# A two-layer kernel on eight cores: another order in the front, at the key norms and for the block maxima

### Which function is being tuned?

```python
mod = t @ Wm + bm                       # 6 shift, scale and gate vectors
y = y + gate_a * s5(_ln(y) * (1 + scale_a) + shift_a)    # scan over tokens
y_norm = _ln(y) * (1 + scale_c) + shift_c                # t @ Wc + bc
y_mod = y_norm * (1 + scale_ff) + shift_ff
x = y + gate_ff * (gelu(y_mod @ W1 + b1) @ W2 + b2)
...
x_mod = _rms(x) * (1.0 + scale_msa) + shift_msa
q, k, v = jnp.split(x_mod @ qkv_w, 3, axis=-1)
q, k = _rope(_rms(q, lnq_w), _rms(k, lnk_w), pos)
attn = softmax(q k^T / sqrt(Dh)) ; x = x + gate_msa * (attn v @ proj_w + proj_b)
mlp = jax.nn.silu(h @ w1_w) * (h @ w3_w) @ w2_w          # h = modulated _rms(x)
x = x + gate_mlp * mlp
```

### Which lines change?

Six things change.

1. **Scan stage on PE.** The warm-up counts of `WARM_S5` go from (18, 6, 6) to (18, 2, 3): the first vectors are cut in two with 2 products of zeros between, 3 follow, and the 6 ahead of `carry(1)` go. The vectors from the rest of Wm and from Wc start earlier and are spread out. Seven products of zeros (`WARM_FIRST`) stand ahead of `norm_T("ff", 0)`. The DMAs of those two weights are issued ahead of the gate rows and of W1.
2. **First feed-forward chunk.** POOL's low part of W1 waits for `scal_set` (the vectors in `scal`), not for the last scan. ACT makes the columns of chunk 1 (`ff_columns(1)`) right after the activations of chunk 0, ahead of two gate copies and `spare_in(3)`, and PE makes its transposes ahead of the gate rows.
3. **Key norms on POOL.** `rstd("k", 0)` comes ahead of the rotation factors of the keys; the memsets of the split tiles and of `v_all`, which came before it, are spread behind `rstd("ff", 3)` and `add_bias(2)`.
4. **Third key norm on PE.** The last pair of hidden columns of chunk 3 goes ahead of `norm_T("k", 2)`, and half of `ff_out(3, 0)` goes between it and `unit(3)`. `ff_residual(3)` on DVE goes ahead of `qk_scale(3)`.
5. **Split of unit 1.** ACT makes the three-fold bf16 copy (`high_part`), and DVE makes the low part `part_h(3, 2)` meanwhile.
6. **Stream of attention.** The first blocks hold 1, 1, 2, 3, 3 and 2 maxima, not 2 each; every shift transpose comes after one further maximum; shift and output transposes go to the free upper halves of banks 4 and 5 (`place_of`, which the stream on PE and DVE now calls), and no longer take a turn of banks 6 and 7.

```diff
@@ -67,17 +67,19 @@
 CARRY = 5
+BLOCK_MAXIMA = (1, 1, 2, 3, 3, 2)
 RATE = 2
-SHIFT_LAG = (1, 2, 2)
+SHIFT_LAG = (1, 1, 1)
 BLOCKS = NT
-WARM_S5 = (18, 6, 6)
+WARM_S5 = (18, 2, 3)
+WARM_FIRST = 7
 WARM_KEYS = (3, 5, 9, 10)
...
 PART_AT = 22
-PROJ_AT = (24, 28)
+PROJ_AT = (24, 29)
 WG_AT = (22, 24)
@@ -427,7 +429,7 @@
                     blocks.append([])
-                    add(int(RATE * (b + 1)) - int(RATE * b))
+                    add(BLOCK_MAXIMA[b] if b < len(BLOCK_MAXIMA) else RATE)
                     if n > 0 and t == OUT_AT:
@@ -435,12 +437,16 @@
             blocks.append([("out", NQ - 1)])
-            planned, last, pos = [], {}, 0
+            planned, last, pos, turn = [], {}, 0, 0
             last_max = max(i for i, e in enumerate(e for entries in blocks for e in entries) if e[0] == "max")
...
                 for kind, arg in entries:
-                    bank = 2 + pos % 2 if i == 0 else (6, 7, 4, 5)[pos % 4] if i == 1 else 6 + pos % 2 if kind == "max" or pos < last_max else 6
+                    if kind in ("shift", "out") and arg < NQ - (kind == "out"):
+                        bank = 4 + arg % 2
+                    else:
+                        bank = 2 + turn % 2 if i == 0 else (6, 7, 4, 5)[turn % 4] if i == 1 else 6 + turn % 2 if kind == "max" or pos < last_max else 6
+                        turn += 1
                     planned[-1].append((pos, kind, arg, bank, last.get(bank, -1)))
@@ -481,10 +491,10 @@
+            d(w_mod[:, :, 3 * D:], rows("L0_cond_Wm")[:, :, 3 * D:]).then_inc(ld_mods, 16)
+            d(w_cond, rows("L0_cond_Wc")).then_inc(ld_mods, 16)
...
-            d(w_mod[:, :, 3 * D:], rows("L0_cond_Wm")[:, :, 3 * D:]).then_inc(ld_mods, 16)
-            d(w_cond, rows("L0_cond_Wc")).then_inc(ld_mods, 16)
@@ -600,7 +610,7 @@
             pool.wait_ge(w1_high, 1)
-            pool.wait_ge(z_ready, NCH)
+            pool.wait_ge(scal_set, 2)
             applied("ff", 0)
@@ -645,6 +655,8 @@
             for weights, lo, hi in ((lnq_w, NT, RT), (small[:, SMALL["lnk"]], 0, NT)):
+                if lo == 0:
+                    rstd("k", 0)
                 w = lambda at: weights[:, at:at + e].unsqueeze(1).to_broadcast([P, hi - lo, e])
@@ -685,10 +687,18 @@
-            rstd("k", 0)
             rstd("ff", 3)
+            pool.wait_ge(s5_out_ready, NCH)
+            for z in range(2):
+                g.memset(slot_view(z)[:, :, SLOTS:, :], 1.0).then_inc(tails_set, 1)
             applied("ff", 3)
             add_bias(2)
+            pool.wait_ge(w1_parted, 1)
+            pool.wait_ge(w2_parted, 1)
+            pool.wait_ge(h_ready, HP)
+            g.memset(v_all[:, :, :, DH:2 * DH], 0.0).then_inc(v_ones_set, 1)
+            pool.wait_ge(v_ones_set, 1)
+            g.memset(v_all[:, :, :, DH:DH + 1], 1.0).then_inc(v_ones_set, 1)
             rotate(0)
@@ -1099,10 +1109,13 @@
                 high = slot_view(u)[:, :, high_slots(u), :]
-                st(v.tensor_copy(high, rows_of(ra[:, z, :]).unsqueeze(2).to_broadcast([P, OT * NH, 3, DH])))
-                st.wait()
+                if u == OWN_AT:
+                    part_h(NCH - 1, 2)
+                else:
+                    st(v.tensor_copy(high, rows_of(ra[:, z, :]).unsqueeze(2).to_broadcast([P, OT * NH, 3, DH])))
+                st.wait(SPLIT_STEPS * u + 2)
                 reach(dve, low_done, u - 1)
-                st(v.tensor_tensor(out=rows_of(r1[:, z, :]), in0=rows_of(ra[:, z, :]), in1=high[:, :, 0, :], op=SU))
+                v.tensor_tensor(out=rows_of(r1[:, z, :]), in0=rows_of(ra[:, z, :]), in1=high[:, :, 0, :], op=SU).then_inc(qsstep, 1)
@@ -1152,12 +1165,11 @@
             qk_split(1)
-            part_h(3, 2)
             part_h(3, 3)
...
             qk_sums(3)
+            ff_residual(3)
             qk_scale(3)
-            ff_residual(3)
             norm_stats("k", 3)
@@ -1386,6 +1398,14 @@
+            def high_part(u):
+                act.wait_ge(qsstep, SPLIT_STEPS * u + 1)
+                if u > 1:
+                    stacked(act, u - 2)
+                a.activation(slot_view(u)[:, :, high_slots(u), :], rows_of(ra[:, u % 2, :]).unsqueeze(2).to_broadcast([P, OT * NH, 3, DH]),
+                             ACT.Copy).then_inc(qsstep, 1)
             def mid_part(u):
@@ -1410,11 +1430,11 @@
             gelus(0, 2, HP)
-            spare_in(3)
+            ff_columns(1)
             act.wait_ge(gates_mm, 2)
...
             gate_in(3, P67[:, D:2 * D])
-            ff_columns(1)
+            spare_in(3)
             gelu(1, 0)
@@ -1448,9 +1468,10 @@
-            k_columns(2)
...
+            k_columns(2)
+            high_part(OWN_AT)
@@ -1596,16 +1617,16 @@
-            def ff_out(c, j):
+            def ff_out(c, j, ks=range(FC)):
...
-                for k in range(FC):
+                for k in ks:
...
-                if j == OT - 1:
+                if j == OT - 1 and FC - 1 in ks:
@@ -1654,8 +1675,10 @@
-            vectors([(w_mod, condT, m) for m in range(4)], FF_OUT, 0).then_inc(mods_mm, 1)
+            vectors([(w_mod, condT, m) for m in range(2)], FF_OUT, 0)
...
+            vectors([(w_mod, condT, m) for m in range(2, 4)], FF_OUT, 2).then_inc(mods_mm, 1)
+            keep_warm(WARM_S5[2], S5_WARM)
@@ -1669,25 +1692,28 @@
-            keep_warm(WARM_S5[2], S5_WARM)
...
+            s5_direct(1)
...
-            s5_direct(1)
+            pe.wait_ge(ld_mods, 16 * 2)
+            vectors([(w_mod, condT, m) for m in range(6, 8)], P67[:, BANK:], 0)
...
+            vectors([(w_mod, condT, m) for m in range(8, 9)], P67[:, BANK:], 2)
...
-            pe.wait_ge(ld_mods, 16 * 2)
-            vectors([(w_mod, condT, m) for m in range(6, 10)], P67[:, BANK:], 0)
+            vectors([(w_mod, condT, m) for m in range(9, 10)], P67[:, BANK:], 3)
+            vectors([(w_cond, condT, m) for m in range(1)], P67[:, BANK:], 4)
...
+            vectors([(w_cond, condT, m) for m in range(1, 2)], P67[:, BANK:], 5)
...
-            vectors([(w_cond, condT, m) for m in range(2)], P67[:, BANK:], 4)
+            vectors([(w_cond, condT, m) for m in range(2, 4)], P67[:, BANK:], 6).then_inc(mods_mm, 1)
...
-            vectors([(w_cond, condT, m) for m in range(2, 4)], P67[:, BANK:], 6).then_inc(mods_mm, 1)
...
+            keep_warm(WARM_FIRST, P67[:, 0:BANK])
@@ -1703,10 +1729,10 @@
             hidden_first(3, HP)
+            norm_T("ff", 1)
             pe.wait_ge(gates_copied, 1)
...
             gate_rows(P67[:, D:2 * D], w_ada, silu_b, 5).then_inc(gates_mm, 1)
-            norm_T("ff", 1)
             pe.wait_ge(w1_parted, 1)
@@ -1734,11 +1760,11 @@
             ff_out(2, 1)
-            hidden(3, 1, 3)
+            hidden(3, 1, HP)
             norm_T("k", 2)
-            hidden(3, 3, HP)
+            ff_out(3, 0, range(HP))
             unit(3)
-            ff_out(3, 0)
+            ff_out(3, 0, range(HP, FC))
             ff_out(3, 1)
@@ -1756,6 +1782,7 @@
                 pe.wait_ge(mstep, SHIFT_STEPS * (m + 1))
+                reach(pe, pv_copied, m - 1)
                 return nc.tensor.transpose(bank[0:SHIFTS * QD * OT, 0:P // 2].bitcast(BF16), shifts[:, :], ident_bf[:, :])
@@ -1796,7 +1823,7 @@
                     reach(pe, pv_copied, n - 1)
-                    pe.wait_ge(bank_used, STREAM_FIRST)
+                    pe.wait_ge(bank_used, STREAM_AT["shift", n] + 1 if n > 0 else STREAM_FIRST)
                 for hd in range(QD):
@@ -1857,7 +1884,8 @@
                         pe.wait_ge(bank_used, STREAM_AT["part", 0] + 1)
-                        pe.wait_ge(pv_copied, NQ - 1 if b == PROJ_AT[1] else NQ - 2)
+                        if b == PROJ_AT[1]:
+                            pe.wait_ge(bank_used, STREAM_AT["out", NQ - 2] + 1)
                         project(PROJ_AT.index(b), 0)
```

15 lines of the change are left out of this document (4 added, 11 removed).

### What did one profiled run look like?

How to read it: one execution, slowest core, us unless ns; L and a number is a source line. 1 busy time by engine, 2 the same in 40 slices (tenths; PEclk the granted TensorE clock), 3 DMA queues, 4 the chain that set the end, 5 groups by cost and what they waited for, 6 DMA issues and landing times.

```text
span 232.1 us, 3796 instructions; the slowest of 8 cores (227.6 to 232.1 us)
## 1 busy us (share of the span) xinstructions
PE 207.8 (90%) x1401; PEld 146.3 (63%) x1401; DVE 164.1 (71%) x385; ACT 112.1 (48%) x184; POOL 71.2 (31%) x104
## 2 busy tenths in 40 slices
PE   8799799599689999999699778797898999999995
PEld 3487699489589869879668323433343444534994
DVE  4958979948742667878896879899888887504312
ACT  6161952225611762862584631515565667853210
POOL 3152011907989535414754163105000000001000
PEclk9959999889979999999799999999999999999999
DMA  5999970000000000027009047091000000000001
GB/s 96 268 280 336 315 268 30 3 0 1 1 1 3 0 0 3 0 45 138 0 0 181 1 89 96 2 311 62 0 3 0 1 3 1 3 1 0 3 0 45
DMA packets 19314, 15.04 MB, mean 65 GB/s; under 512 B 13216, under 2 KB 16736, under 8 KB 19296
## 3 DMA queue, kind: packets, MB, share of 16 engines
q1 hardware_dynamic: 19296, 14.80, 24.3%
HBM read 11.38 MB, written 0.26 MB: 50 GB/s over the span
## 4 chain that ended last, share of the span: by engine, by line
PE 32%; issue 27%; DVE 16%; POOL 14%; DMA 6%; ACT 2%; SPq 1%; POOLq 0%; DVEq 0%; ACTq 0%
PE P L1624 7%; PE P L1607 5%; PE P L1595 4%; DMA s_buf<-in_L_cond_w_w 4%; DMA work<-in_L_cond_Wm 3%; PE P L1902 2%; POOL w_lo L598 2%; PE P L1513 2%; POOL nrm L565 2%; POOL s_buf L678 2%; PE P L1544 2%; POOL s_buf L613 1%; PE P L1580 1%; PE P L1529 1%; PE P L1892 1%
## 5 line engine op out<-in xcount | busy, mean ns | idle before, releaser
L1165 DVE TENSOR_REDUCE pmax<-P 128x1 f32<-128x512 f32 x64 | 41.7, 687 | 7.0 <-PE P L1748 6.9
L1487 ACT ACTIVATE s_buf<-P 128x1024 f32<-128x1024 f32 x32 | 32.6, 1023 | 16.6 <-PE P L1789 16.1
L1523 PE MATMUL P<-zeros_bf 128*128 128x512 bf16 x96 | 26.0, 402 | 2.0 <-DVE s_buf L1078 1.0
L1748 PE MATMUL P<-work,q_st 96*128 96x512 bf16 x64 | 23.4, 384 | 4.0 <-DVE pmax L1165 2.3
L565 POOL TENSOR_TENSOR nrm<-nrm,minus_half 128x2 f32<-128x2 f32 x13 | 10.3, 794 | 54.4 <-DVE nrm L767 53.8
L1358 ACT ACTIVATE s_buf<-P,small 128x256 f32<-128x256 f32 x32 | 13.4, 468 | 18.5 <-PE P L1580 9.8
L1801 PE MATMUL P<-s_buf,v_all 128*32 128x256 f32 x256 | 20.2, 391 | 0.1
L1607 PE MATMUL P<-w_hi,h_hi 128*128 128x256 f32 x64 | 19.5, 305 | 0.0
L1789 PE MATMUL P<-q_st,work 98*128 98x256 bf16 x128 | 19.4, 273 | 0.1
L1607 PE MATMUL P<-w_lo,h_hi 128*128 128x256 f32 x64 | 18.5, 289 | 0.0
L1607 PE MATMUL P<-w_hi,h_lo 128*128 128x256 f32 x64 | 18.5, 289 | 0.0
(11 more groups left out here) (228 smaller groups left out, 460.2 us busy)
## 6 DMA issues: line engine op xcount, KB each, us to landing
v_all<-in_L_cond_W SPq DMA_DIRECT2D x2, 1024.0 KB, 17.3
work<-in_L_cond_adaln_w SPq DMA_DIRECT2D x1, 1536.0 KB, 23.8
s_buf<-in_L_cond_w_w SPq DMA_DIRECT2D x2, 704.0 KB, 7.0
...
work<-in_L_cond_Wm SPq DMA_DIRECT2D x1, 512.0 KB, 6.3
```

The costliest lines, as they stand in the source:

```text
L1165: v.tensor_reduce(out=pmax[:, m, hd, t, half:half + 1], in_=bank, axis=AX.X, op=ALU.max).then_inc(bank_used, 1)
L1487: a.activation(probs[:, b % (PV_LAG + 1), :], (P01, P23)[b % 2][:, :], ACT.Exp).then_inc(p_ready, 1)
L1523: mm(bank, zeros_bf[:, :], zeros_bf[:, :].unsqueeze(1).to_broadcast([P, BANK // P, P]), start=True, stop=True)
L1748: return mm(bank, q_st[0:SP_ROWS, h, t * P:(t + 1) * P], k_st[0:SP_ROWS, h, half * BANK:(half + 1) * BANK], start=True, stop=True)
```

### What were the times without the change?

| | |
|---|---|
| median of 3 runs | 233.75 us (233.59 to 234.09) |
| profiled execution, device time | 233.88 us |
| its span, slowest core (0) | 232.1 us |
| spans of the eight cores | 227.6 to 232.1 us |
| PE busy in the span | 207.8 us (90%) |
| DVE, ACT, POOL busy | 164.1 (71%), 112.1 (48%), 71.2 us (31%) |
| mean granted PE clock, core 0 | 0.963 |

### What happened to the run time?

Faster: a run takes 2.5% less time than it did.

The changed kernel takes 227.12 us (median of 6 executions, 226.44 to 228.48) against 233.35 us of the kernel before beside it: a ratio of 0.9748, 95% interval 0.9705 to 0.9792. The forecast was 224.1 us with 221.0 to 228.5: inside the range, 3.0 us above the point. The profiled execution took 226.86 us with a span of 225.0. In one execution of e1 and in many of e5 to e11, cores of one die or both had a lower clock over their whole length; such cores are left out of every comparison, and of e5 to e11 only the time of the profiled execution is given.

A forecast was written before the change was run, and what follows sets the result against it. The prediction took PE's waits and the clock falls behind them as what the front can give back, plus PE's bank waits in attention. Terms summed to 9.8 us off a 232.1 us span: 222.3, device time 224.1, range 221 to 228.5.

The forecast's parts named there:

- First hidden unit: First feed-forward chunk: with short scal operations and earlier transposes, hidden starts at 43.1, not 44.69; about 1.6 us.
- its clock: Behind the first hidden unit's wait: the short clock fall between 40 and 50 us goes on every core; 1.7 us.
- Second chunk: Feed-forward chunk 1: its columns come ahead of spare_in(3) and two gate copies, shortening PE's 2.20 us wait; 1.1 us.
- fall at 60 to 70 us: Second feed-forward chunk: with a wait of half the size, the clock fall there goes too; 1.7 us.
- first key norm: First key norm: PE no longer waits for POOL's root, held up behind memsets; 0.5 us.
- Third key norm and split: Third key norm to query transposes: hidden columns fill PE's wait, ACT's copy shortens the split; 1.7 us, bounds 0.7 and 3.1.
- Attention: Attention stream: shift and output transposes no longer wait for VectorE to read a bank; 1.5 us, bounds 0.3 and 2.0.
- Rival (e): Attention: the stream does nothing, as VectorE bounds those blocks; 225.4 us, chance 0.06.
- The slowest core: Step on core 0, slowest through its start's fall: scan-stage falls on cores 2.8 us below hardly move it, 222.2 against 222.3.
- rival (a): Scan stage loses its clock without the six zeros, costing 2.7 us; 226.8 on a core with the start's fall, chance 0.13.
- the start's fall: Half clock on core 0 between 10 and 20 us, 6.8 us long, expected to keep that core the slowest.
- two rivals together: Any two of the rivals besides the likeliest case, giving 228.5 us, the top of the range.

The follow-up runs named there:

- e1: The changed kernel with the six products of zeros put back between the second scan input and its carry; 224.25 us, ratio 0.9607.
- e5: The changed kernel with the old order around the third key norm meant to be restored on PE, VectorE and ScalarE; no time given.
- e11: The changed kernel with six zeros back, value-tile memsets behind the pads' memsets, extra zeros at query and fourth-key-norm transposes and at the start; 242.9 us, four cores at low clock.
- e6: The changed kernel with GpSimd's low part of W1 again waiting only for the scan's inputs, not the scales; 229.18 us in the profiled execution.
- e2: The changed kernel with GpSimd's two memsets of the value tile moved behind its last rotation; 226.79 us, ratio 0.9720.
- e3: The changed kernel with unit 1's three-fold copy back on VectorE and the low part part_h(3, 2) behind its split; 227.88 us, ratio 0.9771.
- e4: The changed kernel with attention's stream as before: two maxima a block, old shift lags, banks and waits; 228.08 us, ratio 0.9791.
- e7: The kernel before with only the six products of zeros between second scan input and carry left out; 234.04 us in the profiled execution.

### Why was the prediction right, and what it mis-sized?

- **First hidden unit (1.6) and its clock (1.7):** right, 1.67 us, and 1.97 us long instead of 3.25. e6 puts the first back with one wait, and the low stretch on four cores of eight.
- **Second chunk (1.1), fall at 60 to 70 us (1.7), first key norm (0.5):** right; with the two before them 6.8 against 6.6 us.
- **What the moved memsets cost: missed.** 1.2 us is lost by the table, and e2 has 1.0 of it back at the second key norm. The prediction costed what stands behind GpSimd's root at nothing, because the rotation needs it late. It asked who waits for the memsets and not what VectorE does beside them, although had shown it that price at `scal`.
- **Third key norm and split (1.7):** right up to the query transposes, 1.7 us, with ScalarE's copy at 1.48. e3 shows 0.77 of it as the copy's part; the rest stands on the two traces. Then 0.4 is given back ahead of the fourth key norm's transposes, which the prediction took to move along.
- **Attention (1.5): mis-sized,** 1.1 by the traces and 1.0 by e4, since the first shift transpose waits 0.82 us for its split, and not the 0.4 of the forecast. (Rival (e), the stream at nothing, should read 224.1 + 1.5 = 225.6, not 225.4.)
- **The slowest core: this step failed.** The prediction had rival (a) at 2.7 us and on cores 2.8 us below the slowest, "so the slowest core hardly moves". The low stretch came on five of eight cores of the profiled execution and costs 3.2 us on core 6, and the start's fall, which was to keep its core the slowest, was on core 1 only and cost it 1.4 us (222.7). The fallen cores are now the slowest: 225.0 instead of 222.3, and e1 shows that the missing zeros are the cause.

In one sum: the clean cores came 1.8 us short of the terms (8.0 against 9.8 us), and the slowest stands 3.7 us above core 0 where the forecast had the start's fall at 2.8; 1.8 + 0.9 is the 2.7 us by which the span missed. That the time lies inside the range is owed to the width given for two rivals together, not to the step on the slowest core. Why the low stretch is 6.8 us on these five cores and 3.4 in e7 was not tested. The vectors that the change moved behind this place are not enough to explain it: with the same scan, core 0 of e2, cores 6 and 7 of e3, core 6 of e4 and core 2 of e6 have 3.4 us there.
